# Residual turned on VectorE and moved by DMA, ranks of the second set at 512 tokens

**Trace summary.** How to read it: one execution, slowest core, us unless ns; L and a number is a source line. 1 busy time by engine, 2 the same in 40 slices (tenths; PEclk the granted TensorE clock), 3 DMA queues, 4 the chain that set the end, 5 groups by cost and what they waited for, 6 DMA issues and landing times.

```text
span 118.9 us, 2000 instructions
## 1 busy us (share of the span) xinstructions
PE 114.9 (97%) x639; PEld 102.4 (86%) x639; DVE 62.2 (52%) x131; ACT 57.2 (48%) x114; POOL 18.7 (16%) x69
## 2 busy tenths in 40 slices
PE   6999999999999999999999999999999999999991
PEld 6899888888888889999999888888888889999980
DVE  1756997875699957336372525433242334324311
ACT  2276969957789572454372354422442242242220
POOL 4788002700000042232003004000000000000000
PEclk9999999999999999999999999999999999999999
DMA  3999999173000001002022110000000000001101
GB/s 103 298 330 242 306 252 314 45 229 142 0 0 0 3 8 44 0 0 66 22 70 68 44 44 0 0 6 0 0 0 0 0 0 0 0 3 47 44 24 64
DMA packets 6235, 8.38 MB, mean 70 GB/s; under 512 B 978, under 2 KB 4178, under 8 KB 6226
## 3 DMA queue, kind: packets, MB, share of 16 engines
q1 hardware_dynamic: 5794, 7.74, 22.4%
q10 hardware_dynamic: 432, 0.52, 1.3%
HBM read 7.21 MB, written 1.05 MB: 69 GB/s over the span
## 4 chain that ended last, share of the span: by engine, by line
PE 93%; DVE 2%; DMA 1%; issue 1%; DVEq 1%; ACT 0%; ACTq 0%
PE y_ps L653 8%; PE y_ps L652 8%; PE y_ps L651 8%; PE gate_ps L588 6%; PE gate_ps L594 6%; PE up_ps L590 6%; PE gate_ps L590 6%; PE up_ps L588 6%; PE up_ps L594 6%; PE up_ps L605 3%; PE up_ps L604 3%; PE gate_ps L604 3%; PE gate_ps L605 3%; PE up_ps L603 3%; PE gate_ps L603 3%; PE gate_ps L541 2%
## 5 line engine op out<-in xcount | busy, mean ns | idle before, releaser
L822 DVE TENSOR_TENSOR sg<-up_ps,sg 128x512 f32<-128x512 f32 x16 | 11.1, 692 | 22.0 <-PE up_ps L605 19.2
L651 PE MATMUL y_ps<-wdx,hT_hi 128*128 128x320 f32 (+1 forms) x64 | 20.8, 324 | 0.0
L653 PE MATMUL y_ps<-wdx,hT_lo 128*128 128x320 f32 (+1 forms) x64 | 19.7, 308 | 0.0
L652 PE MATMUL y_ps<-wdx,hT_hi 128*128 128x320 f32 (+1 forms) x64 | 19.6, 307 | 0.0
L426 ACT ACTIVATE hT_hi<-sg 128x512 fp32r<-128x512 f32 x16 | 10.1, 628 | 19.5 <-DVE sg L822 19.5
L353 POOL COPY ad_grp<-ad_raw 128x128 f32 x32 | 9.9, 353 | 51.7 <-DVE wdx L808 43.8
L826 DVE TENSOR_TENSOR hT_lo<-sg,hT_hi 128x512 fp32r<-128x512 f32 x16 | 11.0, 689 | 5.3 <-ACT hT_hi L426 5.3
L420 ACT ACTIVATE sg<-gate_ps 128x512 f32<-128x512 f32 x16 | 9.6, 598 | 8.2 <-PE gate_ps L605 6.5
L652 PEld LDWEIGHTS y_ps<-wdx,hT_hi 128*128 128x128 f32 x64 | 12.1, 189 | 0.0
L651 PEld LDWEIGHTS y_ps<-wdx,hT_hi 128*128 128x128 f32 x64 | 12.1, 188 | 0.0
L653 PEld LDWEIGHTS y_ps<-wdx,hT_lo 128*128 128x128 f32 x64 | 12.0, 188 | 0.0
(11 more groups left out here) (121 smaller groups left out, 212.3 us busy)
## 6 DMA issues: line engine op xcount, KB each, us to landing
w_raw<-in_Wg SPq DMA_DIRECT2D x4, 256.0 KB, 6.4
w_raw<-in_Wu SPq DMA_DIRECT2D x4, 256.0 KB, 7.2
b_raw<-in_B_all SPq DMA_DIRECT2D x4, 256.0 KB, 8.2
bd_raw<-in_B_all SPq DMA_DIRECT2D x32, 32.0 KB, 2.3
w_raw<-in_Wd SPq DMA_DIRECT2D x2, 512.0 KB, 3.9
out_dram<-out_sb SPq DMA_DIRECT2D x8, 128.0 KB, 1.7
ad_raw<-in_A_down SPq DMA_DIRECT2D x1, 512.0 KB, 10.6
x_sb<-in_x SPq DMA_DIRECT2D x1, 512.0 KB, 11.4
```

The lines of the kernel that those rows point to most:

```text
L651: pe.matmul(ps, hT_hi[:, t, group(g)], hi, start=(start and t == ts[0]), stop=False, skip_group_check=True)
L652: pe.matmul(ps, hT_hi[:, t, group(g)], lo, start=False, stop=False, skip_group_check=True)
L653: mm = pe.matmul(ps, hT_lo[:, t, group(g)], hi, start=False, stop=(stop and t == ts[-1]), skip_group_check=True)
L822: dve.tensor_tensor(sg[:, j % 2], up_ps[j % 2][:], sg[:, j % 2], ALU.mult).then_inc(h_ready, 1)
```

**Starting point.**

| | before |
|---|---|
| median time | 120.91 us |
| the profiled execution's own time | 120.69 us |
| its span in the profile | 118.9 us |
| TensorE busy | 114.9 us (97%) |
| VectorE busy | 62.2 us (52%) |
| ScalarE busy | 57.2 us (48%) |
| TensorE's share of the chain that ended last | 93% |
| mean granted TensorE clock | 0.998 of full speed |
| GpSimd busy | 18.7 us (16%) |

**Task.**

```python
x = x + einsum('bct,bcd->bdt', x, w[idx])           # 32x32 matrix for each sequence
gate = x @ Wg + (x @ Ag[idx]) @ Bg[idx]             # 256 -> 1024, rank 16
up   = x @ Wu + (x @ Au[idx]) @ Bu[idx]
h    = silu(gate) * up
x = x + h @ Wd + (h @ Ad[idx]) @ Bd[idx]            # 1024 -> 256, rank 16
```

**Modification.** The transposes of x1 that put the residual into PSUM on TensorE are gone, and so are ScalarE's copies that fed them. Instead VectorE turns x1 in blocks of 32 by 32 out of PSUM (x1_turn) into one of two buffers, SyncE writes them to the output in DRAM with four transfers for each group, waits for these, and reads the group back by tokens (move_x1). VectorE adds it as it takes a group out of PSUM (final, in place of ScalarE's). The groups of the second set are made after the first and second down product (before: first and third), and its ranks after the third for all 512 tokens in one matmul (before: 256 at a time, after the second and fourth). In the opening, VectorE's diagonals come ahead of its constants, the index matmuls come later, and of the dummy matmuls 7, 1 and 1 are made in place of 6, 2 and 2. The ranks of A are also kept in another order, and B's loads are eight for each half in place of two.

```diff
-    WARM, WARM_MORE = 6, 2
+    WARM, WARM_MORE = 7, 1
...
+    TURN_AT = {1: (0,), 2: (1, 2), 3: (3,)}
     AD_AT = [6, 7]
 
-    L0_AFTER = {0: (4, 5), 2: (6, 7)}
-    RANKS_AFTER = {1: 2, 3: 3}
+    L0_AFTER = {0: (4, 5), 1: (6, 7)}
+    RANKS_AFTER = 2
...
-        xT = sb("xT", [P, G, K, P])
+
+        x1_blk = sb("x1_blk", [P, 2, SG, C, K])
+        x1_tok = sb("x1_tok", [P, G, D])
...
+        spare_ps = bank("spare_ps")
...
-        x1T_banks = [y_ps[0], y_ps[1], gate_ps[1], side_ps] + [gate_ps[g % 2] for g in range(GU, G)]
+        x1T_banks = [y_ps[0], y_ps[1], spare_ps, side_ps] + [gate_ps[g % 2] for g in range(GU, G)]
...
-        def load_b(eng, c, m):
-
-            cols = slice(m * I + c * CH, m * I + (c + 1) * CH)
-            eng.dma_start(b_raw[:, c, m], B_all[:, 0:R, cols].rearrange("n r i -> r n i")).then_inc(b_in[c], 16)
+        def load_b(eng, c, n):
+
+            eng.dma_start(b_raw[n * R:(n + 1) * R, c],
+                          B_all[n, 0:R, 0:2 * I].rearrange("r (m i) -> r m i", m=2)[:, :, c * CH:(c + 1) * CH]
+                          ).then_inc(b_in[c], 16)
...
+            def move_x1(g):
+
+                sp.wait_ge(x1_blk_ready, g + 1)
+                for a in range(SG):
+                    sp.dma_start(out_tok[g].rearrange("(b i) (a e) -> a i b e", b=SG, a=SG)[a],
+                                 x1_blk[a * C:(a + 1) * C, g % 2].rearrange("p b j k -> p b (j k)")
+                                 ).then_inc(x1_out[g], 16)
+                sp.wait_ge(x1_out[g], 16 * SG)
+                sp.dma_start(x1_tok[:, g], out_tok[g]).then_inc(x1_tok_in[g], 16)
...
             for g in range(GU):
+                move_x1(g)
+            for g in range(GU):
                 gather_bd(g + GU)
                 store(g)
+                for n in L0_AFTER.get(g, ()):
+                    move_x1(n)
...
-            def x1_out(g):
-                act.wait_ge(x1_lo_ready, g + 1)
-                act.activation(xT[:, g], x1T_ps(g), ACT.Copy).then_inc(xT_ready, 1)
...
-            def final(g):
-                act.wait_ge(y_done, g + 1)
-                if g >= 2:
-                    act.wait_ge(out_sent[g % 2], 16 * (g // 2))
-                act.activation(out_sb[:, g % 2], y_ps[g % 2][:, out_cols(g)], ACT.Copy).then_inc(out_ready, 1)
...
-                    pe.wait_ge(xT_ready, x1T_taken(g - 2))
+                    pe.wait_ge(x1_blk_ready, g - 1)
...
+            def rank_in_whole(m):
+
+                ps = up_ps[m][:]
+                pe.wait_ge(h_ready, KK - 1 + m)
+                pe.wait_ge(x1_hi_ready, G)
+                for k in range(K):
+                    pe.matmul(ps, a_hi[:, m, k].rearrange("p n r -> p (n r)"), xs_hi[:, k], start=(k == 0), stop=False)
+                pe.wait_ge(x1_lo_ready, G)
+                for k in range(K):
+                    pe.matmul(ps, a_hi[:, m, k].rearrange("p n r -> p (n r)"), xs_lo[:, k], start=False, stop=False)
+                for k in range(K):
+                    mm = pe.matmul(ps, a_lo[:, m, k].rearrange("p n r -> p (n r)"), xs_hi[:, k],
+                                   start=False, stop=(k == K - 1))
...
-            def residual(g):
-                pe.wait_ge(xT_ready, (g // GU + 1) * GU)
-                if g >= 2:
-                    pe.wait_ge(out_ready, g - 1)
-                by_k = y_ps[g % 2][:, out_cols(g)].rearrange("q (p k) -> q k p", k=K)
-                for k in range(K):
-                    pe.matmul(by_k[:, k], xT[:, g, k], ident[:], is_transpose=True,
-                              start=(k == 0), stop=False, skip_group_check=True)
...
             def down(g, ts):
                 if ts[0] == 0:
-                    residual(g)
+                    if g >= 2:
+                        pe.wait_ge(out_ready, g - 1)
+                    else:
+                        pe.wait_ge(x1_blk_ready, g + 1)
                     pe.wait_ge(ad_hi_ready, g + 1)
                     pe.wait_ge(ad_lo_ready, g + 1)
                 at = 0 if g % 2 == 0 else LR
-                return down_tiles(g, y_ps[g % 2][:, 0:LR + D], slice(at, at + LR + D), ts, False, ts[-1] == KK - 1)
+                return down_tiles(g, y_ps[g % 2][:, 0:LR + D], slice(at, at + LR + D), ts, ts[0] == 0, ts[-1] == KK - 1)
...
+                if g == 0:
+                    pe.wait_ge(x1_blk_ready, GU)
...
             warm(WARM)
             turn_x(0)
+            l0(0)
             turn_x(1)
-            l0(0)
-            spread_idx()
             l0(1)
             warm(WARM_MORE)
             turn_x(2)
+            l0(2)
             turn_x(3)
-            l0(2)
             l0(3)
+            spread_idx()
             warm(WARM_MORE)
             rank_in(0)
             rank_in(1)
@@ -697,8 +704,9 @@
             def next_set(g):
                 for n in L0_AFTER.get(g, ()):
                     l0(n)
-                if g in RANKS_AFTER:
-                    rank_in(RANKS_AFTER[g])
+                if g == RANKS_AFTER:
+                    for m in range(2):
+                        rank_in_whole(m)
...
-            dve.memset(own[:], 0.0).then_inc(dve_step, 1)
...
-            dve.tensor_scalar(sign_lo[:], row_bit[:], -2.0 / LR, 1.0, ALU.mult, ALU.add).then_inc(consts_ready, 1)
...
+            def x1_turn(g):
+
+                if g >= 2:
+                    dve.wait_ge(x1_out[g - 2], 16 * SG)
+                dve.transpose(x1_blk[:, g % 2].rearrange("p b j k -> p k b j"),
+                              x1T_ps(g).rearrange("p k (b i) -> p k b i", i=C)).then_inc(x1_blk_ready, 1)
...
+            def ranks_place_whole(m):
+                dve.wait_ge(xt_done, H - 1 + m)
+                dve.tensor_tensor(xt[:, m].rearrange("p h (s c) -> p (h s) c", c=C),
+                                  up_ps[m][:].rearrange("p (s c) -> p s c", c=C),
+                                  table_own[:, 2 * HS:].unsqueeze(2).to_broadcast([P, 2 * HS, C]), ALU.mult
+                                  ).then_inc(xt_ready, 1)
+
+            def ranks_lo_whole(m):
+                dve.wait_ge(xt_hi_ready, H - 1 + m)
+                dve.tensor_tensor(xt_lo[:, m], xt[:, m].rearrange("p h t -> p (h t)"), xt_hi[:, m].bitcast(F32),
+                                  ALU.subtract).then_inc(xt_lo_ready, 1)
...
             for g, ns in zip(DVE_DIAG, first):
                 diagonal(dve, g, ns)
+            dve.memset(own[:], 0.0).then_inc(dve_step, 1)
...
+            dve.tensor_scalar(sign_lo[:], row_bit[:], -2.0 / LR, 1.0, ALU.mult, ALU.add).then_inc(consts_ready, 1)
             x1_lo(0)
             x1_lo(1)
-            table_mask()
             a_rest(0)
             a_rest(1)
             x1_lo(2)
             x1_lo(3)
+            table_mask()
...
+                for g in TURN_AT.get(j, ()):
+                    x1_turn(g)
...
+            def with_x1(g, y):
+
+                dve.wait_ge(x1_tok_in[g], 16)
+                return dve.tensor_tensor(out_sb[:, g % 2] if g < G - 1 else last_part[:], y, x1_tok[:, g], ALU.add)
+
+            def final(g):
+                dve.wait_ge(y_done, g + 1)
+                if g >= 2:
+                    dve.wait_ge(out_sent[g % 2], 16 * (g // 2))
+                with_x1(g, y_ps[g % 2][:, out_cols(g)]).then_inc(out_ready, 1)
+
             def second_layer(g):
                 rank_place(g - 1)
                 for n in L0_AFTER.get(g - 1, ()):
                     x1_lo(n)
                 if g + 1 < G:
                     ad_rest(g + 1)
-                if g - 1 in RANKS_AFTER:
-                    ranks_place(RANKS_AFTER[g - 1])
-                    ranks_lo(RANKS_AFTER[g - 1])
+                for n in L0_AFTER.get(g - 1, ()):
+                    x1_turn(n)
+                if g - 1 == RANKS_AFTER:
+                    for m in range(2):
+                        ranks_place_whole(m)
+                    for m in range(2):
+                        ranks_lo_whole(m)
                 rank_lo(g - 1)
+                final(g - 1)
                 if g + 1 < G:
                     bd_rest(g + 1)
 
             for g in range(1, GU):
                 second_layer(g)
             rank_place(GU - 1)
-            ranks_place(RANKS_AFTER[GU - 1])
-            ranks_lo(RANKS_AFTER[GU - 1])
             rank_lo(GU - 1)
+            final(GU - 1)
...
             rank_place(G - 1)
+            with_x1(G - 1, y_ps[(G - 1) % 2][:, out_cols(G - 1)]).then_inc(last_part_ready, 1)
             rank_lo(G - 1)
```

More of the change, by code:

```diff
@@ L82, in cond_resid_kernel @@
         a_raw = sb("a_raw", [P, 2, N, K, R])
-        a_hi = sb("a_hi", [P, 2, K, R, N], F32R)
-        a_lo = sb("a_lo", [P, 2, K, R, N], F32R)
+        a_hi = sb("a_hi", [P, 2, K, N, R], F32R)
+        a_lo = sb("a_lo", [P, 2, K, N, R], F32R)
         xt = sb("xt", [P, 2, 2, HT])
@@ L143, in cond_resid_kernel @@
         x1_lo_ready = sem("x1_lo_ready")
-        xT_ready = sem("xT_ready")
+        x1_blk_ready = sem("x1_blk_ready")
+        x1_out = [sem(f"x1_out{g}") for g in range(G)]
```

(70 more changed lines are left out.)

**Outcome.** New time over old: 1.075, so slower.

The changed kernel took 130.14 us (median of 4 runs, 129.21 to 131.6) against 120.79 us before (4 runs), a ratio of 1.075 with a 95% interval of 1.0692 to 1.0808. It is slower by 9.4 us. The ratio leaves out the slowest execution of each kernel (131.6 and 122.74 us), each over 1.5% above that kernel's fastest.

What follows compares the result with a forecast made beforehand. TensorE was taken to bound nearly the whole run. Gains of 3.2 us (transposes, opening, rank matmuls and end) stood against an estimated new 3 us wait eating nearly all of them; forecast 119.9 us, range 117.2 to 122.4.

Steps and rivals of the forecast that it cites:

- TensorE sets the time: Whole run: TensorE, 97% busy, bounds nearly all of it; work taken from it counts in full unless another engine makes it wait.
- The wait in the third down product, estimated at 3 us: Third down product: TensorE waits 3 us for the ranks' rounding rest, queued on VectorE behind turns awaiting stores; possibly 1 us.
- The same wait in the first set's tiles: First set's tiles: turns waiting on stores behind Wd's transfers might also hold TensorE up, by 3 us.
- the strongest way to be slower: First set's tiles: turns waiting on stores also hold TensorE up by 3 us, ending at 123.5 us; slower overall had chance 0.14.
- The removed transposes, 1.8 us: Residual on TensorE: 16 transposes removed, 0.11 us each, give back 1.8 us.
- The opening, 1.0 us: Start: VectorE's constants leave the way to the first diagonal, counted 0.6 us, plus 0.4 us for two fewer dummies.
- The end, part of 0.4 us: End of the run: ScalarE's copy comes off it; together with wider rank matmuls this gives some 0.4 us.

**Why the prediction missed.**

The main cause of the slowdown is this: the turned blocks have two buffers, VectorE works in order, and the turn of a group waits until the stores of the group two before it have landed in DRAM. Everything behind the turn on VectorE waits with it, and TensorE needs some of that. With a buffer for each group and nothing else altered the kernel took 120.09 us, and not 130.14. The two waits of TensorE (2.4 + 0.2 us in the first set's tiles, 3.6 us in the third down product) and the low clock behind them (1.7 and 2.6 us by the windows) come to 10.5 us; the run without them is 10.05 us shorter.

The prediction's sum was 3.2 us of gain against one new wait of 3 us. It missed by 10.2 us (119.9 forecast, 130.14 measured) in three ways: a second wait with its clock, 4.3 us, stood outside the sum; the wait in the sum cost 6.2 us with its clock; and the gain was 0.6 us. The sum as written, 120.9 - 3.2 + 3, gives 120.7 us; the 119.9 us takes the wait at 2.2 us, without a working.

- **TensorE sets the time (right).** The loss lies where TensorE waited or ran at the low clock: 4.4 us in the first set's tiles and 5.6 us around the down products behind them, net of what the change gave there. From the second set's tiles on, the kernel after and all four kernels altered from it (a buffer for each group, B in two loads, the rank rest ahead of the turns, dummies in the wait) take the same 53.0 us.
- **The wait in the third down product, estimated at 3 us (right in its mechanism, too small).** The prediction expected VectorE's rank rest, which TensorE needs, to come late behind turns that wait for stores, and added up issues, landings and a read; the wait was 3.64 us. The prediction took 0.36 us for each issue from a transfer of the output; a store of turned blocks takes about 0.46 us from one start to the next. What was missing altogether is the clock behind the wait: at 0.50 for 5.0 us of work, 2.6 us more. That this is a cost of its own was shown by putting 15 dummy matmuls into the wait: the clock stayed at 1.00 and that stretch became 2.4 us shorter, though the awaited result came no sooner. With the rank rest put ahead of these turns instead, and nothing else moved, the stretch became 4.9 us shorter, so its place in VectorE's order made most of the wait. The term "about 3 us" should have been about 6.
- **The same wait in the first set's tiles (the step that failed).** The turns of the first set's groups also wait for stores. The prediction named that, at 3 us, only as the strongest way to be slower, and left it out of the sum. It cost 2.6 us of waiting and 1.7 us of clock. The prediction took the transfers of Wd, the down weights, as what would delay the stores. The chief delay was SyncE: group 0 was turned at 22.97 us and its stores were issued only at 28.87 us. Sixteen B loads took 7.5 us to issue where four had taken 2.5, which moved all transfers behind them by 4.2 us. With B in two loads for each half again VectorE's longest wait fell from 6.6 to 3.2 us, and TensorE's wait in these tiles was gone. 2.2 us of that fall are stores landing sooner; the other 1.2 us only mean that the tiles began later in that execution. Wd has a part too: the stores landed 3.3 us behind their last issue there, against 1.6 us as a rule. The sizes were in the profile before: SyncE was at work almost without a pause from the start to 24.67 us, the B loads among it, and the diff quadruples their number.
- **The removed transposes, 1.8 us (right as far as the stretches show it; no run takes them out alone).** With a buffer for each group, the stretch with the first set's tiles and one down product is 0.2 us shorter than before. The stretch with the next three is 0.45 us shorter; there the wider rank matmuls give 0.13 us (2.75 against 2.88 us), and some 0.4 us is given back where the rank rest comes behind two turns of 0.4 us and the rank product starts 0.2 us late, twice.
- **The opening, 1.0 us (mis-sized, and in most traces a loss).** VectorE's constants did leave the way, but the first diagonal product came only 0.08 us sooner, since the added first dummy takes 0.24 us for each of its two pieces and holds the transposes of x until 4.42 us. The ranks began 0.49 us sooner (8.92 against 9.41 us), and the second tile of gate products 0.3 us. In the traces of the four kernels altered from it, in which the opening's work on TensorE is the same, the second tile began 0.4 to 1.0 us later than before. In all five ScalarE waits for B's first half, which it begins to round at 13.2 to 14.5 us; before, it began at 12.74 us without such a wait. The number of loads is not shown to be the cause: with B in two loads, but its ranks still in the new order, that half landed as late (14.44 us) as with eight (14.28 us). The new order and the rest of the opening were not tried apart, so why B comes later stays open.
- **The end, part of 0.4 us (wrong sign).** The prediction counted ScalarE's copy coming off the end. VectorE now takes the seventh group out ahead of the last rank placement, which starts at 123.71 us in the trace after, and TensorE waits 0.4 us for it. The last stretch gained 0.4 us, where its four residuals alone should have given 16/2 x 0.11 = 0.9 us.

Without TensorE's two waits the change is worth 0.6 us (120.09 us against 120.70, the median of all 7 runs of the kernel before), not the 3.2 us that the prediction set against its wait.

**What to carry to other kernels.**

Work that moves from a full engine to one that is half idle takes its waits along: an in-order engine that waits for a transfer holds up everything behind it, so a wait for a DRAM round trip belongs behind what the full engine needs, or needs a buffer for every use. Before a change adds transfers, lay its issues end to end on the issuing engine (here 0.35 to 0.62 us each at the median of a kind, and not in order of size) and see when the first awaited one goes out. A hole in a dense TensorE stream can cost more than its length. Here holes of 2.6 and 3.6 us were followed by half the clock, and one of 1.1 us, in the kernel with the rank rest ahead of the turns, was not.

**What was not expected of the hardware.**

- The clock's cost behind a hole came near the hole's own size: 1.7 us behind 2.6 us, 2.6 us behind 3.6 us, by the windows. It was not the same in every execution: with 15 dummy matmuls in the later wait, TensorE's wait in the first set's tiles was 2.4 us again, but the clock behind it cost about 3.2 us.
- A block turn of 128 x 256 float32 values on VectorE took 0.44 us, as long as a subtraction of that shape from PSUM (0.42 us).
- A transfer of 32 KB takes SyncE as long to issue (0.43 us) as one of 256 KB of weights (0.43 to 0.47 us).
